# Transposes two sets behind the scores, a second probability buffer, the network's end in the next chunk, and x reloaded in halves

## The chip, the core and the metric

The kernel runs on one core of a Trainium2 chip. The core has a matrix engine (TensorE, PE in the profile), VectorE (DVE), ScalarE (ACT), GpSimd (POOL), SyncE (SP), whose queue issues the DMAs here, and 16 DMA engines. Each engine works through its own instructions in order; they meet at semaphores. Matrix results go to PSUM, all else lies in SBUF. The metric is the device time of one execution in microseconds (us).

## What is computed

A transformer block on x of 4 sequences x 1024 positions x 256, float32: attention with 16 query heads of 128 and 4 key/value heads (values of 16), rotary embedding, a mask that leaves 64 near keys and the 32 front ones, then a network 256 to 1024 to 256 whose weights are dequantised from 4 bits with a low-rank part. A normalisation stands before and behind each.

```python
q = apply_rope((x @ wq).reshape(B, S, N_HEAD, DQK), cos, sin)
k = apply_rope((x @ wk).reshape(B, S, N_KV_HEAD, DQK), cos, sin)
scores = jnp.einsum('bhqd,bhkd->bhqk', q, k) / np.sqrt(DQK).astype(np.float32)
attn = jax.nn.softmax(scores + mask[None, None, :, :], axis=-1)
out = jnp.einsum('bhqk,bhkd->bhqd', attn, v)          # then out @ wo
...
x2 = jax.nn.relu(x1 @ w_up + b_up + x1 @ w_up_lora_a @ w_up_lora_b)
y2 = x2 @ w_down + b_down + x2 @ w_down_lora_a @ w_down_lora_b
...
x = x + _layernorm(attention(_layernorm(x)))
x = x + _layernorm(network(_layernorm(x)))
```

## The kernel before

The 4096 positions are cut into **8 chunks** of 512. Two chunks make a sequence; an even chunk (half 0) starts one and copies the front keys and values anew, so its key and value windows take more DMAs (6 instead of 4 for the keys of a group, 8 instead of 4 or 6 for a part of the values). The first and last chunk have bodies of their own (FIRST, FINAL); the six between run in a loop of two bodies (MIDDLE, `over_chunks`).

A chunk has **16 slots**, one per set of scores: 4 groups of heads x 4 sets. In slot n PE does the scores of set n (`scores`), the transposes of the probabilities of set n-1 (`transposes`), the product with the values for set n-2 (`values`), and then the jobs that the table JOBS lists for that slot. Around the scores the other engines run in a fixed order:

- DVE: maxima of set n (`maxima`), low half of the probabilities n-1 (`prob_low`), sum of the value parts n-2, every fourth time the division (`normalise_heads`), rotations that are waiting (`flush`), then its share of the jobs.
- ACT: high half n-1 (`prob_high`), four exponentials of set n (`exp`), then its share of the jobs.
- `exp` of set n needs the transposes of set n-1, as there is one buffer `prob`. The scores of set n need `exp` of n-2 (two PSUM buffers). The transposes of a set also need `prob_low` of the set before it, as there is one PSUM buffer `ps_t`.

**Jobs.** "rope" is a projection tile of q or k: PE's product, ACT swaps the halves (`turned`, two buffers, so tile n needs tile n-2 rotated), POOL multiplies by the sines (L1139), DVE by the cosines (L1002), and the sum is made by DVE (`rotate`, L1011) or, for the nine tiles in ON_POOL, by POOL (L1183). A q group must be rotated, and a key group copied into windows by DMA (`key_pairs`), when the scores of that group begin: group g at slot 4g. "ot" transposes the attention heads once DMAs have moved them (`move_heads`), "wo" is the output projection with a normalisation and a residual add on POOL (`residual`, x in `x1`), "xa" transposes the normalised result (`normalise_x1`, L823), "up" 0 to 7 and "down" 0 to 3 are the network; POOL adds the residual at its end (`finish`) and SP stores it (`store`). "xn", "vt" and "vw" prepare the next chunk's x and values. LAST marks a job for the chunk before, NOW for this one, NEXT for the next. The jobs' PSUM banks are four in a ring, each claimed when the fourth job back is done with it.

A normalisation is a chain over engines: DVE takes statistics (`ln_stats`, L928 to L938), POOL the power -1/2 and the shift (`power`, L1165 and L1169), ACT or DVE applies it. For x of the next chunk that is `stats_x` and `power_x` (slot 7), `normalise_x` (slot 9); for x1 it is `stats_x1` and `power_x1` (end of slot 5, slot 6) and `normalise_x1` (end of slot 6).

SP's queue is one list per chunk: windows, heads, loads and stores, each behind its wait, so that whatever stands behind an unfinished wait is late, too.

## Time and profile before

| | |
|---|---|
| median of 3 runs | 894.02 us (890.78 to 894.36) |
| profiled execution | 893.05 us |
| its span, first to last instruction | 891.3 us |
| PE busy | 770.2 us, 86% |
| DVE, ACT, POOL busy | 588.7 (66%), 553.9 (62%), 471.3 (53%) |
| mean granted clock of PE | 0.941 |
| longest waits of PE | transposes for exp 37.7 us, scores for key windows 12.6 us |
| reload of x, 512 KB | 3.6 us from issue to landing |
| heads' move, 128 KB each | 2.4 us from issue to landing |

Busy time is the time with an instruction in work. PE's clock has two levels, 1.2 and 2.4 GHz; a granted clock of 1.00 in a window is the upper one all through, 0.50 the lower. A row of a window gives its length, then for PE, PE's weight loads, DVE, ACT and POOL the busy us with the number of instructions, then the granted clock, the DMA engines' busy share and GB/s. A timeline row gives an instruction's start and length, and in brackets how long its engine stood idle before it and what ended that. Neighbouring rows of one engine can overlap a little, since instructions are pipelined: the next one's start tells what one of them really takes.

### The profile page before, as it was taken

How to read it: one execution, taken by the hardware profiler on the slowest of the kernel's cores; microseconds unless marked ns; L12 is line 12 of the kernel's file. 1: busy time of each engine (PE TensorE's matmuls, PEld its weight loads, DVE VectorE, ACT ScalarE, POOL GpSimd, SP SyncE). 2: the span in 40 equal slices, each digit the busy share in tenths (PEclk: the TensorE clock that was granted, in tenths of full speed). 3: DMA queues.
4: the chain of work that ended last, by engine and by line, in shares of the span. 5: the costliest groups of instructions: out<-in, count | busy, mean ns of one | idle time of the engine just before them, and what ended most of it. 6: DMA issues, size and time to landing. Idle time of an engine off the chain costs nothing.

```text
span 891.3 us, 18249 instructions
## 1 busy us (share of the span) xinstructions
PE 770.2 (86%) x5922; PEld 669.7 (75%) x5922; DVE 588.7 (66%) x1289; ACT 553.9 (62%) x1274; POOL 471.3 (53%) x444
## 2 busy tenths in 40 slices
PE   5778699799978998899978998989978999889666
PEld 3557577688866896788867886778957888779566
DVE  5577557876667666786667765786676766776444
ACT  3565457667657666686566665776675676776232
POOL 1544324775537654676546754575546764576121
PEclk9899799999989999999988999999998999999778
DMA  6341103200251012300143002400143001400100
GB/s 204 84 105 23 49 2 79 61 2 13 40 116 31 2 25 70 72 2 13 35 90 61 2 14 68 86 1 13 19 98 66 4 15 37 90 2 13 48 1 24
DMA packets 133393, 39.67 MB, mean 45 GB/s; under 512 B 117264, under 2 KB 131488, under 8 KB 133296
## 3 DMA queue, kind: packets, MB, share of 16 engines
q1 hardware_dynamic: 133296, 38.44, 18.9%
q8 instruction: 53, 0.87, 0.4%
q14 instruction: 44, 0.36, 0.1%
HBM read 15.11 MB, written 4.19 MB: 22 GB/s over the span
## 4 chain that ended last, share of the span: by engine, by line
PE 38%; DVE 19%; ACT 16%; issue 15%; POOL 5%; SPq 4%; DMA 2%; DVEq 0%; ACTq 0%; POOLq 0%
PE ring L566 27%; PE ps_s L529 4%; ACT turned L782 4%; DVE nmax L883 3%; ACT prob L756 3%; ACT turned L781 3%; ACT scratch L823 2%; DVE st L928 2%; DVE qrot L1002 2%; PE ps_t L539 2%; DVE p_l L887 2%; DVE xa L948 1%; POOL rstd L1165 1%; DVE osum L898 1%; ACT scratch L807 1%
## 5 line engine op out<-in xcount | busy, mean ns | idle before, releaser
L1139 POOL TENSOR_TENSOR turned<-turned,cs 128x512 f32<-128x512 f32 x160 | 205.9, 1295 | 181.3 <-ACT turned L782 180.6
L756 ACT ACTIVATE prob<-ps_s,nmax 128x128 f32<-128x128 f32 x512 | 146.3, 370 | 113.9 <-DVE nmax L883 113.8
L1002 DVE TENSOR_TENSOR qrot<-ring,cs 128x512 f32<-128x512 f32 x128 | 88.3, 690 | 106.0 <-ACT turned L782 105.7
L781 ACT ACTIVATE turned<-ring 64x512 f32<-64x512 f32 x160 | 95.2, 595 | 100.2 <-PE ring L566 86.7
L529 PE MATMUL ps_s<-kall,qrot 128*128 128x128 f32 x1024 | 143.7, 284 | 0.0
L529 PEld LDWEIGHTS ps_s<-kall,qrot 128*128 128x128 f32 x1024 | 128.3, 195 | 0.5
L1165 POOL TENSOR_TENSOR rstd<-vareps,minus_half 128x2 f32<-128x2 f32 (+1 forms) x56 | 42.1, 752 | 159.2 <-DVE vareps L938 159.2
L566 PE MATMUL ring<-xt_h,wq_h 128*128 128x512 f32 x256 | 115.7, 452 | 8.6 <-DVE xt_l L1022 3.9
L539 PE MATMUL ps_t<-id,prob 128*128 128x128 f32 x512 | 81.8, 284 | 37.9 <-ACT prob L756 37.7
L566 PE MATMUL ring<-xt_l,wq_h 128*128 128x512 f32 x256 | 107.5, 420 | 0.0
L566 PE MATMUL ring<-xt_h,wq_l 128*128 128x512 f32 x256 | 106.8, 417 | 0.0
L763 ACT ACTIVATE p_h<-ps_t 128x512 f16<-128x512 f32 x128 | 76.4, 597 | 41.0 <-PE ps_t L539 39.2
L1183 POOL TENSOR_TENSOR qrot<-qrot,turned 128x512 f32<-128x512 f32 x72 | 94.9, 1318 | 12.6 <-issue 9.4
L883 DVE TENSOR_REDUCE nmax<-ps_s 128x4 f32<-128x512 f32 x128 | 87.2, 681 | 20.5 <-PE ps_s L529 15.2
L887 DVE SCALAR_TENSOR_TENSOR p_l<-ps_t,p_h 128x512 f16<-128x512 f32 x128 | 87.3, 682 | 16.5 <-ACT p_h L763 16.5
L782 ACT ACTIVATE turned<-ring 64x512 f32<-64x512 f32 x160 | 94.4, 590 | 1.9
L539 PEld LDWEIGHTS ps_t<-id,prob 128*128 128x128 f32 x512 | 60.7, 145 | 43.9 <-ACT prob L756 43.9
L1144 POOL TENSOR_TENSOR x_l<-scratch,x_h 128x512 fp32r<-128x512 f32 x56 | 73.8, 1329 | 29.7 <-DVE x_h L1034 29.7
L566 PE MATMUL ring<-wdn_h,x_h 128*128 128x256 f32 x256 | 75.2, 294 | 1.9 <-POOL x_l L1144 1.6
L566 PE MATMUL ring<-ot_h,wup_h 128*128 128x256 f32 x256 | 75.2, 294 | 1.7 <-DVE ot_l L1022 1.4
L566 PE MATMUL ring<-ot_l,wup_h 128*128 128x256 f32 x256 | 72.7, 284 | 0.0
L566 PE MATMUL ring<-ot_h,wup_l 128*128 128x256 f32 x256 | 72.5, 283 | 0.0
(114 smaller groups left out, 1739.4 us busy)
## 6 DMA issues: line engine op xcount, KB each, us to landing
kall<-kall SPq DMA_DIRECT2D x160, 64.0 KB, 2.3
vwin<-vnat SPq DMA_DIRECT2D x144, 38.2 KB, 2.0
xa<-in_L_attn_x SPq DMA_DIRECT2D x8, 512.0 KB, 3.8
scratch<-in_L_attn_x SPq DMA_DIRECT2D x8, 512.0 KB, 3.6
out<-scratch SPq DMA_DIRECT2D x16, 256.0 KB, 2.1
scratch<-in_L_attn_wq SPq DMA_DIRECT2D x4, 512.0 KB, 5.5
oall<-oall SPq DMA_DIRECT2D x14, 128.0 KB, 2.4
cs<-in_tables SPq DMA_DIRECT2D x2, 512.0 KB, 8.2
```

The costliest lines, as they stand in the source:

```text
L529: mm = pe.matmul(to[:, k, :], qrot[:, g % 2, blk, :, :].rearrange("p r q -> p (r q)"), keys(g, s, k), start=False, stop=True, skip_group_c ...
L539: e = pe.transpose(ps_t[:, k * P:(k + 1) * P], prob[:, k, :], id32[:, :])
L566: mm = pe.matmul(to, a[pa], b[pb], start=first and i == 0 and j == 0, stop=last and i == len(terms) - 1 and j == len(PASSES) - 1)
L756: e = nc.scalar.activation(prob[:, k, :], ps_s[n % 2][:, k, :], ACT.Exp, bias=nmax[:, n % 2, k:k + 1])
L763: nc.scalar.activation(p_hl[0][:, m % 2, :], ps_t[:, :], ACT.Copy, scale=PSCALE).then_inc(ph_done, 1)
L781: nc.scalar.activation(turned[0:64, n % 2, :], ps[64:128, :], ACT.Copy)
L782: nc.scalar.activation(turned[64:128, n % 2, :], ps[0:64, :], ACT.Copy).then_inc(swapped, 1)
L883: V.tensor_reduce(nmax[:, n % 2, :], ps_s[n % 2][:, :, :], AX_X, ALU.max, negate=True).then_inc(max_done, 1)
L887: V.scalar_tensor_tensor(p_hl[1][:, m % 2, :], ps_t[:, :], PSCALE, p_hl[0][:, m % 2, :], ALU.mult, ALU.subtract).then_inc(pl_done, 1)
L1002: V.tensor_tensor(rotated(n), in_blocks(tile, ring[bank][:, :]), in_blocks(tile, cs[:, (half + label) % 2, 0, :]), ALU.mult).then_inc(take ...
L1139: G.tensor_tensor(turned[:, n % 2, :], turned[:, n % 2, :], cs[:, (half + label) % 2, 1, :], ALU.mult).then_inc(sin_done, 1)
L1183: G.tensor_tensor(rotated(n), rotated(n), in_blocks(ROPE_ORDER[n], turned[:, n % 2, :]), ALU.add).then_inc(rot_done, 1)
```

## The change

1. **Lag.** In slot n PE now does the transposes of set n-2 and the values of n-3, with `prob_high`, `prob_low`, `sum_parts` and `normalise_heads` moved along. `prob` has two buffers, and `exp` of set n needs the transposes of n-2.
2. **Jobs.** up 7, down 2 and down 3 are done one chunk later (label OLD) in slots 0 to 2; up 4 to 6, down 0 and down 1 move back to slots 11 to 14. ot, wo, xa, up 0 to 3 come one slot later, k2 moves from slot 0 to 3, k3 from 2 to 7. x1's statistics and powers come one slot later as well, x's don't. The second chunk has a body of its own (SECOND), FINAL does all of the network's end in slots 11 to 14.
3. **SP's queue.** The key windows of group 1 come at the start of a chunk; x1 is reloaded in two halves, the first ahead of the values; the store of the second half moves to the next chunk.
4. **Setup.** `dna_t`, the transposed low-rank weights, goes into `scratch`, and its first transposes move from slot 4 to slot 10.

```diff
 JOBS = {
-    0: [(NOW, rope("q", 1, 1)), (NOW, rope("k", 2))],
-    1: [(NOW, rope("q", 1, 2))],
+    0: [(OLD, ("up", 7)), (NOW, rope("q", 1, 1))],
+    1: [(OLD, ("down", 2)), (NOW, rope("q", 1, 2))],
+    2: [(OLD, ("down", 3)), (NOW, rope("q", 1, 3))],
+    3: [(NOW, rope("q", 2, 0)), (NOW, rope("k", 2))],
+    4: [(LAST, ("ot", 0)), (LAST, ("ot", 1)), (NOW, rope("q", 2, 1))],
+    5: [(LAST, ("wo", 0)), (LAST, ("wo", 1)), (NOW, rope("q", 2, 2))],
     6: [(NOW, rope("q", 2, 3))],
-    7: [(NOW, rope("q", 3, 0)), (LAST, ("xa", 0)), (LAST, ("xa", 1))],
-    8: [(NOW, rope("q", 3, 1)), (LAST, ("up", 0)), (LAST, ("up", 1))],
+    7: [(NOW, rope("q", 3, 0)), (NOW, rope("k", 3))],
+    8: [(NOW, rope("q", 3, 1)), (LAST, ("xa", 0)), (LAST, ("xa", 1))],
+    9: [(LAST, ("up", 0)), (LAST, ("up", 1)), (NOW, rope("q", 3, 2))],
...
-    14: [(LAST, ("down", 2)), (LAST, ("down", 3)), (NEXT, rope("q", 0, 3)), (NEXT, ("vw", 0))],
+    14: [(LAST, ("up", 5)), (LAST, ("up", 6)), (NEXT, rope("q", 0, 3)), (NEXT, ("vw", 0))],
...
+LAST_OF_FINAL = {11: [("down", 0)], 12: [("down", 1), ("up", 4)], 13: [("up", 5), ("up", 6), ("up", 7)],
+                 14: [("down", 2), ("down", 3)]}
...
-        prob = sb("prob", [P, 4, KEYS])
+        prob = sb("prob", [P, 2, 4, KEYS])
...
+            def reload_x(c, f, body=None):
+
+                held(sp, x1_free, 1 if body == SECOND else c * 2 - 2 + f)
+                sp.dma_start(x1[:, 2 * f:2 * f + 2, :], x_v[bass.ds(c - 1, 1), :, 2 * f:2 * f + 2, :].rearrange("a p t d -> p (a t) d")
+                             ).then_inc(ld_x1[f], 16)
...
                     scores(c, n, body, half, seq)
-                    if body != FIRST or n >= 1:
-                        transposes(c, n - 1, body)
                     if body != FIRST or n >= 2:
-                        values(c, n - 2, body, half, seq)
+                        transposes(c, n - 2, body)
+                    if body != FIRST or n >= 3:
+                        values(c, n - 3, body, half, seq)
...
                 act.wait_ge(max_done, sets(c, n))
-                if not (isinstance(c, int) and c == 0 and n == 0):
-                    act.wait_ge(t_done, sets(c, n - 1))
+                if not (isinstance(c, int) and c == 0 and n < 2):
+                    act.wait_ge(t_done, sets(c, n - 2))
...
-                    if n == 6 and body != FIRST:
+                    if n == 7 and body != FIRST:
                         normalise_x1(c, 0)
                         normalise_x1(c, 1)
...
-                    if n == 6 and body != FIRST:
+                    if n == 7 and body != FIRST:
                         stats_x1(c, 1)
                     if n == 7 and body != FINAL:
                         stats_x(c, NEXT)
...
-                    if n == 5 and body != FIRST:
+                    if n == 6 and body != FIRST:
                         stats_x1(c, 0)
...
                     if n == 7 and body != FINAL:
                         power_x(c, NEXT)
-                    if n == 6 and body != FIRST:
+                    if n == 7 and body != FIRST:
                         power_x1(c, 1)
```

Three places in the order of instructions matter. The first is **POOL in the middle of a chunk**, from the rotation of a q tile over the powers to the next sines (`rstd` of width 2 is x1's, of width 4 the next x's; `turned` is a sine product, `qrot` a rotation; REGISTER_ALU and ISA rows do no work on data). Before, slots 6 and 7:

```order
L1183 TENSOR_TENSOR qrot<-qrot,turned 128x16x32
L1165 TENSOR_TENSOR rstd<-vareps,minus_half 128x2
L1169 TENSOR_TENSOR nmr<-minus_mean,rstd 128x2
L1136 REGISTER_ALU
L1139 TENSOR_TENSOR turned<-turned,cs 128x512
L1183 TENSOR_TENSOR qrot<-qrot,turned 128x16x32
L1164 ISA
L1165 TENSOR_TENSOR rstd<-vareps,minus_half 128x4
L1136 REGISTER_ALU
L1139 TENSOR_TENSOR turned<-turned,cs 128x512
```

Now, slot 7:

```order
L1200 TENSOR_TENSOR qrot<-qrot,turned 128x16x32
L1181 ISA
L1182 TENSOR_TENSOR rstd<-vareps,minus_half 128x4
L1182 TENSOR_TENSOR rstd<-vareps,minus_half 128x2
L1186 TENSOR_TENSOR nmr<-minus_mean,rstd 128x2
L1154 REGISTER_ALU
L1157 TENSOR_TENSOR turned<-turned,cs 128x512
```

The power of x1's second half stood a slot ahead of x's; now it stands behind it, with the sines of two tiles behind both.

The second is **DVE in the same place**: before, slot 7, from the cosines of q(2,3) on.

```order
L1002 TENSOR_TENSOR qrot<-ring,cs 128x16x32
L882 REGISTER_ALU
L883 TENSOR_REDUCE nmax<-ps_s 128x4
L887 SCALAR_TENSOR_TENSOR p_l<-ps_t,p_h 128x512
L898 TENSOR_REDUCE osum<-ps_v 128x68
L942 REGISTER_ALU
L928 BN_STATS st<-xa 128x6 x4
```

Now, slot 7:

```order
L898 TENSOR_REDUCE nmax<-ps_s 128x4
L902 SCALAR_TENSOR_TENSOR p_l<-ps_t,p_h 128x512
L913 TENSOR_REDUCE osum<-ps_v 128x68
L943 BN_STATS st<-scratch 128x6 x2
L311 REGISTER_ALU
L947 BN_AGGR mv<-st 128x2 x2
L949 REGISTER_ALU
L951 TENSOR_SCALAR minus_mean<-mv 128x2
L953 TENSOR_SCALAR vareps<-mv 128x2
L957 REGISTER_ALU
L943 BN_STATS st<-xa 128x6 x4
```

Both statistics now follow one another in one slot, and the next maxima stand behind both.

The third is **SP at the start of an even chunk**. Before, from the heads' move on (`oall`), the key windows of group 1 (`kall`) stood behind more values (`vwin`):

```order
L377 DMA oall<-oall 64x8x64 x2
L365 DMA vwin<-vnat 32x3x204 x4
L325 REGISTER_ALU
L330 DMA kall<-kall 128x4x32 x4
L334 DMA kall<-kall 128x4x32 x2
```

Now they open the chunk, with the load of x and the first half of x1 (`scratch`) behind them and the values after that:

```order
L337 DMA kall<-kall 128x4x32 x4
L341 DMA kall<-kall 128x4x32 x2
L323 DMA xa<-in_L_attn_x 128x4x256
L448 DMA scratch<-in_L_attn_x 128x2x256
L372 DMA vwin<-vnat 32x3x204
```

The group's windows have moved from behind the heads and eight more window copies to the front.

## Rows read from the trace of the kernel before

**Rows 1.** Waits of PE: who waited for whom, us in total, times, longest.
```profile
PE ps_t L539 <- ACT prob L756: 37.7, 27, 2.4
PE ps_s L519 <- DMA kall<-kall: 12.6, 4, 4.0
...
PE ring L610 <- DMA oall<-oall: 8.5, 4, 4.2
```

**Rows 2.** Windows of one slot: us, busy us by engine (xcount), PEclk, DMA.
```profile
134.34:138.92 4.58, 4.58 (x36) 3.86 (x35) 3.19 (x7) 3.84 (x10) 2.31 (x3) 1.00 0.39 59
143.50:146.69 3.19, 3.19 (x29) 2.73 (x29) 1.72 (x3) 2.82 (x5) 2.06 (x2) 1.00 0.71 205
357.79:362.62 4.83, 4.39 (x45) 3.70 (x45) 2.85 (x5) 3.88 (x10) 3.76 (x3) 1.00 0.47 77
362.62:368.96 6.34, 6.20 (x52) 5.64 (x52) 5.87 (x15) 3.84 (x9) 3.17 (x3) 1.00 0.59 140
187.29:193.32 6.03, 6.03 (x54) 5.57 (x53) 5.16 (x9) 5.34 (x14) 5.00 (x4) 1.00 0.00 0
325.40:334.76 9.36, 9.36 (x81) 8.74 (x81) 5.84 (x14) 3.21 (x8) 3.05 (x3) 1.00 0.19 30
```

**Rows 3.** Windows, slots 0 to 4, second to eighth chunk.
```profile
138.92:164.87 25.95, 23.49 (x194) 19.88 (x193) 20.27 (x41) 18.36 (x42) 13.26 (x11) 1.00 0.46 104
236.28:268.58 32.30, 26.72 (x192) 22.53 (x191) 20.91 (x44) 19.23 (x45) 14.75 (x13) 0.89 0.42 98
...
sum 206.99, PE 176.21 PEld 148.88 DVE 144.01 ACT 131.79 POOL 99.15; mean PE 25.17 PEld 21.27 DVE 20.57 ACT 18.83 POOL 14.16
```

**Rows 4.** Windows, slot 5 to the first up, third and fourth chunk.
```profile
268.58:287.20 18.62, 14.86 (x120) 11.83 (x119) 14.00 (x40) 15.16 (x34) 13.96 (x16) 1.00 0.20 31
368.96:388.45 19.49, 15.96 (x122) 13.08 (x121) 14.65 (x42) 15.31 (x34) 14.42 (x18) 0.91 0.09 14
```

**Rows 5.** Timeline of SP queue, third chunk: start us, us, operation.
```profile
251.01 1.32 SPq L377 DMA_DIRECT2D oall<-oall  x2
```

**Rows 6.** Windows, granted clock around waits.
```profile
254.00:258.00 4.00, 3.72 (x22) 3.12 (x22) 3.41 (x7) 2.75 (x8) 2.61 (x3) 0.57 0.40 68
262.00:266.00 4.00, 4.00 (x32) 3.94 (x32) 1.71 (x4) 1.64 (x5) 0.23 (x1) 0.68 0.59 169
278.00:282.00 4.00, 2.82 (x22) 2.13 (x22) 3.26 (x10) 3.94 (x10) 3.25 (x6) 1.00 0.58 89
382.00:386.00 4.00, 3.75 (x22) 3.02 (x21) 2.52 (x8) 3.86 (x10) 2.88 (x4) 0.75 0.00 2
```

**Rows 7.** Timeline of PE, fourth chunk: start us, us, operation [idle before].
```profile
385.09 0.28 PE L525 MATMUL ps_s<-mband,id 128*128 128x128 bf16 x2 [0.26 <-POOL qrot L1183]
```

**Rows 8.** Timeline of DVE, fourth chunk.
```profile
379.65 0.74 DVE L928 BATCH_NORM_STATS2 st<-scratch 128x6 f32<-128x256 f32 x2
...
384.97 1.39 DVE L928 BATCH_NORM_STATS2 st<-xa 128x6 f32<-128x256 f32 x4
```

**Rows 9.** Timeline of POOL, fourth chunk.
```profile
379.28 1.27 POOL L1183 TENSOR_TENSOR qrot<-qrot,turned 128x512 f32<-128x512 f32 x1
381.46 0.71 POOL L1165 TENSOR_TENSOR rstd<-vareps,minus_half 128x2 f32<-128x2 f32 x1 [0.91 <-DVE vareps L938]
...
387.18 1.02 POOL L1165 TENSOR_TENSOR rstd<-vareps,minus_half 128x4 f32<-128x4 f32 x1 [2.15 <-DVE vareps L938]
```

**Rows 10.** Timeline of ACT, fourth chunk.
```profile
381.28 2.29 ACT L823 ACTIVATE scratch<-scratch,nmr,rstd 128x256 f32<-128x256 f32 x4
```

**Rows 11.** Timeline of PE, first chunk.
```profile
57.78 0.38 PE L519 MATMUL ps_s<-mfull,id 128*128 128x512 bf16 x1 [2.93 <-issue]
...
72.39 1.10 PE L654 MATMUL ring<-scratch 128*128 128x512 f32 x2 [3.23 <-DVE scratch L979]
```

**Rows 12.** Page, costliest groups: busy us, mean ns of one.
```profile
L763 ACT ACTIVATE p_h<-ps_t 128x512 f16<-128x512 f32 x128 | 76.4, 597 | 41.0 <-PE ps_t L539 39.2
...
L887 DVE SCALAR_TENSOR_TENSOR p_l<-ps_t,p_h 128x512 f16<-128x512 f32 x128 | 87.3, 682 | 16.5 <-ACT p_h L763 16.5
```

More of the change, by code:

```diff
@@ L96 @@
 LN = 3
-FIRST, MIDDLE, FINAL = "first", "middle", "final"
+FIRST, SECOND, MIDDLE, FINAL = "first", "second", "middle", "final"
 def jobs_of(body, slot):
     found = [j for j in JOBS[slot] if not (body == FIRST and j[0] == LAST)
-             and not (body == FINAL and j[0] == NEXT)]
+             and not (body in (FIRST, SECOND) and j[0] == OLD) and not (body == FINAL and j[0] == NEXT)]
+    if body == FINAL and slot >= min(LAST_OF_FINAL):
+        found = [(LAST, job) for job in LAST_OF_FINAL.get(slot, [])]
     if body == FIRST:
@@ L241, in build @@
         ld_x = sem("x_loaded")
-        ld_x1 = sem("x_reloaded")
+        ld_x1 = [sem(f"x_reloaded{f}") for f in range(2)]
         ld_cs = [sem(f"tables{i}_loaded") for i in range(HALVES)]
@@ L446, in body_of @@
                 more_values(c, 2, half, seq)
-                key_pairs(c, 1, half)
                 more_values(c, 3, half, seq)
@@ L688, in _ @@
             over_chunks(pe, body_of)
+            transposes(NC - 1, SLOTS - 2, FINAL)
+            values(NC - 1, SLOTS - 3, FINAL, 1, NC // 2 - 1)
             transposes(NC - 1, SLOTS - 1, FINAL)
-            for m in (SLOTS - 2, SLOTS - 1):
-                values(NC - 1, m, FINAL, 1, NC // 2 - 1)
+            values(NC - 1, SLOTS - 2, FINAL, 1, NC // 2 - 1)
+            values(NC - 1, SLOTS - 1, FINAL, 1, NC // 2 - 1)
             for plan in epilogue:
```

74 lines of the change are left out of this document (37 added, 37 removed).

## The prediction

> **What bounds the kernel now.** TensorE (PE) carries eight chunks of 16 slots. I first read the list of who waits for whom on PE: the transposes of the probabilities wait 37.7 us in all for ScalarE's exponentials, the scores 12.6 us for key windows copied by DMA, the head transposes 8.5 us for their DMA [rows 1]. Then I cut the trace at the first scores of each slot. A slot with nothing but attention and one projection tile takes 3.19 us, one with two tiles 4.58, head transposes and a tile 4.83 of which PE is busy 4.39, output projection and a tile 6.34, two "up" jobs and a tile 6.03, two "down" jobs, a tile and the small value transposes 9.36 [rows 2]. So a projection tile costs 1.39, an up (6.03-3.19)/2 = 1.42, a down about 2.86 (0.45 of that slot being the value transposes). PE is the limit where slots run at these lengths; what matters is where they don't.
>
> That is in two places of a chunk. I write S0, S5 and so on for the time at which a slot's scores start. **Slots 0 to 4** hold 4.58 + 3.19 + 4.58 + 4.39 + 6.34 = 23.08 us of PE work. In the seven chunks from the second on they took 206.99 us [rows 3], 7 x 23.08 = 161.6 of it work: **45.4 us are lost**, about 9 in each chunk that starts a sequence (even chunks) and 3 to 5.6 in the others. **From S5 to the first up** are 14.0 us of work (3.19 + 3.19 + about 4.5 + 3.17), and it takes 18.6 (even) or 19.5 (odd) [rows 4]: 4.6 to 5.5 lost per chunk.
>
> **The lag of two sets.** Before, transposes of set n-1 in slot n need exp n-1. Afterwards transposes n-2 need exp n-2, long done. But they also need the low probabilities of set n-3, which VectorE (DVE) writes right after the maxima of set n-1, and that order is not moved. One exp batch takes 1.14 us behind the maxima, the low part 0.6. So a wait caused by a late DVE shrinks by about 0.6 us and doesn't vanish. Where exp itself is late, it goes. In slots 0 to 2, where two or three of these waits stand, another edit helps more: up 7, down 2 and down 3 of the older chunk bring 1.42 + 2.86 + 2.86 = 7.1 us of PE work there that DVE and ScalarE hardly feel, and take the same from slots 12 to 14, which had no waits. PE work as a whole is unchanged.
>
> **The start of a chunk.** In even chunks the SyncE queue is on the path: the heads' move, two copies, was issued from 251.0 to 252.3 [rows 5] and takes 2.4 us to land (table above), the key windows of group 1 stood behind it and behind four more copies. Afterwards those windows come before. The queue then has to wait for the values of set 13 (about S0 + 2.0, one slot later than before): eight copies at 0.65 us, as in [rows 5], to S0 + 7.2, six key copies to 11.2, two loads to 12.4, then the next eight, which need the values of set 15 (S0 + 4.61 + 6.05 + about 2 = 12.7) and end at 17.9; heads' move issued by 19.2 and landed by 21.3. The head transposes come at 4.61 + 6.05 + 6.05 + 4.58 + 1.7 = 23.0. That is a slack of 1.7 us, and both DMA waits go. With them goes low clock: in the window after the first one the granted clock averages 0.57, that is mostly the lower level, 1.2 GHz [rows 6].
>
> What is left in slots 0 to 5: down 3's normalisation and final add on GpSimd (POOL) now fall into slot 3, ahead of the two sine products; POOL's rotation of q(2,0) then ends near S3 + 9.9, DVE turns k2 and splits the heads to 11.7, and the output projection, ready at 10.6, waits **1.1 us**. I take 1.3 per chunk with small change, 2.3 in the second chunk, whose slots 0 to 2 hold one tile each. Gain: 45.4 - 6 x 1.3 - 2.3 = **35.3 us**. Ends: 28 if the slack above is used up in each even chunk, 40 if nothing is left over.
>
> **The middle of a chunk.** Slot n of the new order is slot n-1 of the old from the output projection on, so the odd chunk's rows from S5 = 368.96 serve as the new slots 6 to 8. Three things differ. k3 joins slot 7. The statistics of the next x, in slot 7 as before, now come directly behind the second half of x1's statistics, which moved from slot 6 into 7. And on POOL the power for x stands ahead of the power for x1's second half, so that half waits for all of x's statistics. Step by step, in the clock of [rows 7 to 10]:
> - POOL ends the rotation of q(2,3) at 379.28 + 1.27 = 380.55. Scores of set 8 need it (they waited for such a rotation before, too, 0.26 us [rows 7]); PE is there at 377.4. Wait: 3.2.
> - DVE: x1's second half from 379.65 to 381.3, then x's, some 2.1 us long (from 384.97 to the power's start at 387.18), to 383.4 [rows 8, 9]. POOL: x's power takes 1.0, to 384.45, x1's 0.95, to 385.4 [rows 9]; before, it was through at 382.4.
> - ScalarE normalises the second half, four tiles taking 2.29 [rows 10] and so two 1.1, to about 386.5; PE's xa 1 ends at 387.0.
> - POOL's sines of q(3,0) and k3 (1.3 each) and the rotation follow to 389.25. ScalarE's turn of q(3,1) needs that rotation (two buffers): to 390.45. The heads of xa 0 take it to 391.05 and DVE's rest to **391.8**, when up 0 can start; slot 9 now begins with up 0, where slot 8 used to have a tile in front of it.
>
> S6 to up 0 is 391.8 - 368.96 = 22.85 us for 14.05 us of work, against 19.5 from S5 before: 3.35 worse, 3.65 in an even chunk, where the same chain starts 0.5 earlier but 18.6 is to be beaten. That is 6 x 3.5 = **21 us** given back in the six chunks that have a next x. The last chunk has none: 0.1.
>
> **The clock there** is a cost that no row of before shows for this pattern. Three waits of 3.2, 2.4 and 3.0 us follow one another. After one of the longest waits for exp (2.4 us, [rows 1]) the clock averaged 0.75 in a window of 4 us, which is 1.0 us lost; around the same wait in another chunk it stayed at 1.00 [rows 6]. The first two slow stretches end in waits and are hidden, the third delays. Ends: 0, and 3.0 us more per chunk than before (the two windows at an even chunk's start, 0.57 and 0.68, lose (0.43 + 0.32) x 4 = 3.0); I take 1.0, what the one wait cost, 6.5 us in all with half a us in the last chunk.
>
> The Trainium skill, "TensorE: Matmul & The Clock Gate", section "HAM oscillation — how this bites in real kernels", says that waits which come back in every tile make the array pay the change of clock each time. The even chunks' start agrees (0.57), the chunk that stayed full after 2.36 us doesn't. [...]
>
> **The ends.** First chunk: k2 leaves slot 0 and k3 slot 2, so the weight splits behind them come some 3 us earlier, and the 2.93 us wait for key windows goes; the first up weights still wait for a load and for DVE (3.23 us) [rows 11]. I take -4, between 0 and -7. Tail: the last set's transposes now need the low part of set 14, made after the last exp: 0.60 + 0.68 us [rows 12], +1.3. Reloading x in halves, one more store position and one DVE buffer less cost nothing: each half is asked for 10 us or more before the residual add, hidden behind slots 3 and 4. Without that cover a load (3.6 us in the table above) would stand ahead of that add.
>
> **Sum** against the profiled execution's 893.05: -35.3 + 21 + 0.1 + 6.5 - 4 + 1.3 = -10.4. That execution is 1.0 below the median of the runs, 894.02, so **883.6 us**.
>
> **Rivals.** (1) *The middle costs no more than before*: the chain is as long as I say only if DVE, ScalarE and POOL are each late in turn; the 14.05 us of work could fit into 19 us if the low clock and POOL's lateness of the earlier slots shrink with the waits. For it: all three engines are idle at times there. Against: every step has its own row. Without 21 + 6.5: 856; half of it, 870. (2) *Slower through the clock*: the waits hold the array at 1.2 GHz behind slot 5's wait and in slots 8 and 9. Without any clock cost I forecast 877.1, so it decides from (894.0 - 877.1) / 6 = 2.8 us per chunk more than before; with 3.0 us in slots 8 and 9 and 1.1 at slot 5 (its wait once more) it is 877.1 + 6 x 4.1 = 902. For it: three waits within 15 us, no row has that. Against: two of the three slow stretches end in a wait. (3) *The lag does little*: DVE's lateness holds transposes in slots 0 to 4, too, 10 us of the gain fall away: 893.5. Against: those slots now have 7 us more of PE work. (4) *The queue still binds* in the even chunks, 3 x (2.6 + 1.6 + 3.0) us of waits and clock: 905.
>
> **How the numbers follow.** Forecast 0.52 (its own range 873 to 892), (1) 0.18, (2) 0.15, (3) 0.10, (4) 0.05. The range of 8 in 10 reaches down into the first rival and up towards the clock rival: 862 to 899. 0.5% (4.5 us) is about what can be told from no change here. Faster by more: 0.46 of the forecast, all of (1), 0.03 of (3) = 0.67. Within: 0.06, 0.07 of (2), 0.07 of (3) = 0.20. Slower: 0.13.
>
> **What the profile will show.** Right, if: S0 to S6 is near 33.3 us in all chunks from the third on, with no wait for the heads' DMA or group 1's key windows; scores of set 8 wait some 3 us for a rotation on POOL; the second xa job and up 0 wait some 2.5 to 3 us each; S6 to up 0 is 22 to 24.5 us; the wait of transposes for exp is gone and a smaller one for the low part stands in its place. Wrong, if S6 to up 0 stays near 19 us (then 856 to 870), if the heads still come late, or if clock windows of 0.5 fill slots 9 and 10.

## The result

| | kernel before | kernel after |
|---|---|---|
| median of 8 runs | 893.74 us (890.78 to 894.64) | 887.79 us (882.34 to 889.02) |
| ratio | | 0.9919 (95% interval 0.9891 to 0.9947) |
| profiled execution | 893.05 us | 882.81 us |
| span | 891.3 us | 881.0 us |
| mean granted clock | 0.941 | 0.945 |

The change makes the kernel 6 us faster. The forecast was 883.6 us, the sum for the profiled execution -10.4 us; that execution came out 10.3 us shorter in span. The median is 4 us above the forecast: the eight executions of the new kernel lie in two groups (882.3 to 882.8 and 887.5 to 889.0), the profile is of the quicker one, and a profile of the slower one is among the experiments.

Who waited for whom on PE, kernel after (us in total, times, longest):

```profile
PE ring L578 <- DVE ot_l L1037: 28.7, 16, 2.8
PE ps_t L551 <- DVE p_l L902: 13.5, 13, 3.9
...
PE ps_s L537 <- issue: 6.7, 4, 2.9
PE ps_s L531 <- DMA kall<-kall: 5.8, 4, 3.5
PE ps_s L537 <- POOL qrot L1200: 5.8, 2, 2.9
PE ps_s L531 <- POOL qrot L1200: 5.8, 2, 2.9
PE ring L622 <- DMA oall<-oall: 4.5, 2, 3.8
...
PE ps_s L531 <- issue: 2.8, 1, 2.8
```

The list answers to [rows 1]. The 37.7 us for exp are gone; 13.5 us for the low probabilities stand in their place. New at the top is a wait of the network and the output projection for rests that DVE makes (28.7 us), and one of the scores of set 8 for rotations on POOL, 2.85 to 2.88 us in each of seven chunks, which the list spreads over four lines (two of them put down to "issue").

Slots 0 to 5 in the second, third, fifth and last chunk (the rows answer to [rows 3], with one slot more):

```profile
137.14:164.07 26.93, 25.10 (x215) 21.42 (x215) 21.16 (x43) 19.90 (x47) 14.57 (x12) 1.00 0.43 95
230.92:264.03 33.11, 31.82 (x273) 28.51 (x273) 23.44 (x52) 21.34 (x50) 17.65 (x16) 1.00 0.41 96
...
430.29:464.18 33.89, 32.07 (x273) 28.51 (x273) 22.63 (x51) 20.19 (x48) 16.43 (x15) 1.00 0.39 90
...
728.45:761.51 33.06, 31.73 (x275) 28.48 (x274) 23.50 (x52) 21.75 (x51) 18.30 (x17) 1.00 0.33 70
sum 226.36, PE 216.15 PEld 192.51 DVE 161.22 ACT 147.77 POOL 121.40; mean PE 30.88 PEld 27.50 DVE 23.03 ACT 21.11 POOL 17.34
```

PE is now busy in 216.15 of 226.36 us, at the upper clock throughout, where it was busy in 176.21 of 206.99. From the scores of set 6 to the first up, third, fourth and last chunk (answers to [rows 4]):

```profile
264.03:286.73 22.70, 15.77 (x120) 13.41 (x119) 16.08 (x45) 16.28 (x36) 16.71 (x19) 0.92 0.07 11
362.25:384.81 22.56, 15.86 (x122) 13.49 (x121) 15.94 (x44) 16.27 (x36) 16.56 (x19) 0.92 0.02 4
761.51:781.22 19.71, 15.62 (x122) 13.46 (x121) 14.09 (x35) 16.16 (x36) 15.59 (x18) 0.91 0.03 5
```

The same work takes 22.6 us where the next x has to be prepared beside it and 19.7 us in the last chunk, which has no next x.

**The whole difference in five stretches.** Times are starts of PE instructions in the two traces. The change moves 8.94 us of work per chunk out of the third stretch into the first (up 7, 1.42; two downs, 5.72; one slot's attention, 3.19 - 1.39 = 1.80), 1.80 only into the second chunk. S6 is the mark after the change where S5 was it before.

| stretch | before | after | moved | difference | forecast |
|---|---|---|---|---|---|
| to the second chunk's start | 138.92 | 137.14 | 0 | -1.8 | -4 |
| S0 to S5 or S6, 7 chunks | 206.99 | 226.36 | +55.44 | -36.1 | -35.3 |
| from there to up 0, 7 chunks | 134.05 | 155.30 | 0 | +21.2 | +21.1 |
| up 0 to next S0, 6 chunks | 314.12 | 262.42 | -53.64 | +1.9 | +6.0 (clock) |
| last up 0 to the end | 97.22 | 99.78 | -1.80 | +4.4 | +1.8 |
| sum | | | | -10.3 | -10.4 |

### The profile page after: what moved, and what is told of

It is laid out like the page before. It is cut to its first block, busy times and chain, and to the rows that moved or that the text cites. A ratio compares the mean times of both kernels' runs of the same rounds, so it can differ in the third digit from the quotient of the medians.

```text
span 881.0 us, 17859 instructions
## 1 busy us (share of the span) xinstructions
PE 758.6 (86%) x5922; PEld 667.1 (76%) x5922; DVE 584.8 (66%) x1289; ACT 552.5 (63%) x1274; POOL 467.8 (53%) x443
## 4 chain that ended last, share of the span: by engine, by line
PE 46%; ACT 17%; DVE 17%; issue 10%; POOL 5%; DMA 2%; SPq 2%; ACTq 0%; DVEq 0%; POOLq 0%
PE ring L578 32%; PE ps_s L541 6%; ACT turned L796 5%; ACT prob L770 4%; ACT turned L795 3%; DVE nmax L898 3%; PE ps_t L551 3%; ACT scratch L837 3%; DVE st L943 3%; DVE qrot L1017 2%; POOL rstd L1182 2%; DVE p_l L902 2%; POOL qrot L1200 1%; DMA kall<-kall 1%; SPq L337 1%
## 5 line engine op out<-in xcount | busy, mean ns | idle before, releaser
L541 PE MATMUL ps_s<-kall,qrot 128*128 128x128 f32 x1024 | 146.0, 287 | 0.0
L541 PEld LDWEIGHTS ps_s<-kall,qrot 128*128 128x128 f32 x1024 | 130.1, 197 | 0.6
L578 PE MATMUL ring<-xt_h,wq_h 128*128 128x512 f32 x256 | 110.4, 431 | 6.7 <-DVE xt_l L1037 4.0
L1182 POOL TENSOR_TENSOR rstd<-vareps,minus_half 128x2 f32<-128x2 f32 (+1 forms) x56 | 41.9, 752 | 138.5 <-DVE vareps L953 138.5
L578 PE MATMUL ring<-xt_l,wq_h 128*128 128x512 f32 x256 | 103.8, 406 | 0.0
L578 PE MATMUL ring<-xt_h,wq_l 128*128 128x512 f32 x256 | 103.4, 404 | 0.0
L578 PE MATMUL ring<-ot_h,wup_h 128*128 128x256 f32 x256 | 79.0, 309 | 19.4 <-DVE ot_l L1037 19.4
L551 PE MATMUL ps_t<-id,prob 128*128 128x128 f32 x512 | 81.5, 284 | 14.1 <-DVE p_l L902 13.5
L578 PE MATMUL ring<-ot_l,wup_h 128*128 128x256 f32 x256 | 75.7, 296 | 0.0
L578 PE MATMUL ring<-ot_h,wup_l 128*128 128x256 f32 x256 | 75.5, 295 | 0.0
L551 PEld LDWEIGHTS ps_t<-id,prob 128*128 128x128 f32 x512 | 62.9, 147 | 15.6 <-issue 15.5
```

What stands on the lines that cost most here:

```text
L541: mm = pe.matmul(to[:, k, :], qrot[:, g % 2, blk, :, :].rearrange("p r q -> p (r q)"), keys(g, s, k), start=False, stop=True, skip_group_c ...
L551: e = pe.transpose(ps_t[:, k * P:(k + 1) * P], prob[:, m % 2, k, :], id32[:, :])
L578: mm = pe.matmul(to, a[pa], b[pb], start=first and i == 0 and j == 0, stop=last and i == len(terms) - 1 and j == len(PASSES) - 1)
```

## The experiments

Sums over the same stretches tell most of them apart ("start" is S0 to S6, for kernels with the old jobs S0 to S5; "middle" from there to up 0; "rest" up 0 to the next S0). Each kernel's ratio is to the kernel before, timed on the same chip. The three sums come from one profiled execution each, which need not lie at the median: that of m3_k3_slot6 took 903.5 us, 4.4 above it.

| kernel | start | middle | rest | median | ratio (95%) |
|---|---|---|---|---|---|
| before | 207.0 | 134.1 | 314.1 | 893.7 | 1 |
| b_keys_first | 209.4 | 133.8 | 314.3 | 896.3 | 1.0020 (1.0007 to 1.0034) |
| b_lag2 | 229.1 | 144.8 | 309.3 | 918.2 | 1.0283 (1.0248 to 1.0318) |
| b_lag2_keys | 217.4 | 148.7 | 309.1 | 911.5 | 1.0192 (1.0171 to 1.0213) |
| j_jobs_only | 231.9 | 158.0 | 265.0 | 892.3 | 0.9993 (0.9974 to 1.0011) |
| a_lag1 | 226.2 | 159.7 | 265.6 | 889.5 | 0.9964 (0.9948 to 0.9980) |
| a_keys_back | 265.0 | 151.9 | 265.4 | 922.1 | 1.0309 (1.0280 to 1.0339) |
| after | 226.4 | 155.3 | 262.4 | 887.8 | 0.9919 (0.9891 to 0.9947) |
| m1_pool_order | 226.7 | 143.1 | 258.3 | 867.3 | 0.9705 (0.9691 to 0.9719) |
| m2_stats_later | 226.4 | 138.5 | 260.4 | 863.8 | 0.9667 (0.9654 to 0.9680) |
| m3_k3_slot6 | 226.3 | 174.3 | 263.3 | 899.1 | 1.0062 (1.0046 to 1.0077) |
| m4_rotate_first | 227.6 | 138.9 | 260.7 | 865.1 | 0.9680 (0.9665 to 0.9696) |
| m5_tiles_first | 218.8 | 156.1 | 262.1 | 876.4 | 0.9805 (0.9788 to 0.9821) |

### The middle: POOL's order, then the place of the statistics

```diff
                     if n == 7 and body != FIRST:
                         power_x1(c, 1)
                     for plan in slots[n]:
                         item(c, plan, half)
+                    if n == 7 and body != FINAL:      # stood ahead of power_x1
+                        power_x(c, NEXT)
```

> The kernel after, with one change: in slot 7 POOL computes the power for the next x behind the sines of the slot's tiles and not ahead of them. In the trace of the kernel after (chunk 4) POOL stands idle for 2.65 us, to 376.47, until DVE has the statistics of x, while the turned halves of q(3,0) lie there from 375.77 on; sines, rotation, ScalarE's turn of q(3,1), the heads and rests of xa and up 0 hang on it. Theory A (POOL's order holds up the chain): the rotation of q(3,0) ends some 1.8 us earlier, up 0's wait falls from 2.85 to about 1.1 us in six chunks, 10 us less and 0 to 6 us of low clock on top: ratio to the kernel before 0.975 to 0.982. Theory B (PE's two earlier waits and DVE, which is late anyway, set the chain's end): up 0 still waits over 2.3 us, ratio 0.990 to 0.993.

Measured: ratio 0.9705, better than expected. POOL's timeline in the middle of the fourth chunk, kernel after:

```profile
372.57 1.25 POOL L1200 TENSOR_TENSOR qrot<-qrot,turned 128x512 f32<-128x512 f32 x1
376.47 1.69 POOL L1182 TENSOR_TENSOR rstd<-vareps,minus_half 128x4 f32<-128x4 f32 x2 [2.65 <-DVE vareps L953]
378.23 0.20 POOL L1186 TENSOR_TENSOR nmr<-minus_mean,rstd 128x2 f32<-128x2 f32 x1
378.38 2.50 POOL L1157 TENSOR_TENSOR turned<-turned,cs 128x512 f32<-128x512 f32 x2
380.84 1.28 POOL L1200 TENSOR_TENSOR qrot<-qrot,turned 128x512 f32<-128x512 f32 x1
```

and the same place of m1_pool_order:

```profile
370.93 0.19 POOL L1186 TENSOR_TENSOR nmr<-minus_mean,rstd 128x2 f32<-128x2 f32 x1
371.07 2.51 POOL L1157 TENSOR_TENSOR turned<-turned,cs 128x512 f32<-128x512 f32 x2
373.55 1.00 POOL L1182 TENSOR_TENSOR rstd<-vareps,minus_half 128x4 f32<-128x4 f32 x1
374.53 1.26 POOL L1200 TENSOR_TENSOR qrot<-qrot,turned 128x512 f32<-128x512 f32 x1
```

The idle 2.65 us in front of the powers is gone; sines run while DVE makes the statistics of x. The middle shrinks by 12.2 us over the chunks, and the rest by 4.1 us. From up 0 to the end of slot 9, where low clock follows up 0's wait (shown below), it is 4.4 us less over six chunks. Theory A stands; B falls.

```diff
-                    if n == 7 and body != FINAL:
-                        stats_x(c, NEXT)
                     items(c, slots[n], half, seq)
+                    if n == 8 and body != FINAL:
+                        stats_x(c, NEXT)              # POOL's power_x likewise, behind slot 8's items
```

> The kernel after, with the statistics of the next x taken by DVE behind the items of slot 8 (was: ahead of those of slot 7) and their power on POOL behind the items of slot 8. Theory A (statistics of x and their power are the chain in the middle): POOL is free from 375.2 on instead of 378.4, up 0 comes as soon as PE has the slot's attention: its wait of 2.85 us falls under 0.5 in six chunks, 15 us less, and slot 9 takes 6.0 us in all chunks instead of 10.4 in four of them, for the low clock goes too (1.5 us in each of four): ratio to before 0.968 to 0.976. Theory B (the work only moves: normalising x then comes late for the first transposes of x in slot 10, or DVE is late for scores 10): the same microseconds appear at slot 10, ratio 0.988 to 0.994.

Measured: 0.9667, a little better than theory A's range. The middle's sum falls from 155.3 to 138.5 us: 19.73 to 19.93 us per chunk, the last chunk's 19.7. So the statistics of the next x and their power, at that place, were the whole surplus of the other chunks over the last one. Against the kernel before (134.1) 4.4 us are left, which no run takes apart. Part of the surplus does move, as theory B has it, but a small part (some 4 us in six chunks): slot 11 takes 7.35 to 7.56 us instead of 6.85, since x is normalised later and its rests with it ("xt_l" waits 7.0 us in all, 4.0 in the kernel after). **This kernel beats both**: 863.8 us.

```diff
-    6: [(NOW, rope("q", 2, 3))],
-    7: [(NOW, rope("q", 3, 0)), (NOW, rope("k", 3))],
+    6: [(NOW, rope("q", 2, 3)), (NOW, rope("k", 3))],
+    7: [(NOW, rope("q", 3, 0))],
```

> The kernel after, with the tile k3 in slot 6 instead of slot 7. Theory A (chain of statistics and POOL): one sine of 1.28 us goes from in front of the rotation of q(3,0) to in front of that of q(2,3), for which scores 8 wait 2.88 us: the wait at scores 8 grows by 1.3, that of up 0 shrinks by 1.3, time within 0.5% of the kernel after (ratio to before 0.988 to 0.996). Theory C (k3, which the change put into slot 7, is what lengthens the middle): up 0's wait falls by over 1.3 us and scores 8's doesn't grow, 7 x 1.3 to 7 x 3 us less: ratio 0.968 to 0.982.

Measured: 1.0062, 11 us slower than after in the medians; both theories missed. PE's waits in the fourth chunk:

```profile
382.04 0.39 PE L537 MATMUL ps_s<-mband,id 128*128 128x128 bf16 x2 [5.93 <-POOL qrot L1200]
...
389.32 0.66 PE L634 MATMUL ring<-id,scratch 128*128 128x128 f32 x4 [1.80 <-ACT scratch L837]
...
393.39 0.38 PE L578 MATMUL ring<-ot_h,wup_h 128*128 128x256 f32 x1 [1.72 <-DVE ot_l L1037]
```

Scores 8 wait 5.93 us instead of 2.88, so 3.05 more, not 1.3, and up 0 1.1 less. POOL takes a slot's sines together ahead of the rotation of the slot's first tile, and here DVE and ScalarE, too, do k3 ahead of what the power of x1 needs. The place of k3 is not what lengthens the middle; slot 7 is the better one.

### The start: three parts that hang on one another

```diff
-                    if body != FIRST or n >= 2:
-                        transposes(c, n - 2, body)
-                    if body != FIRST or n >= 3:
-                        values(c, n - 3, body, half, seq)
+                    if body != FIRST or n >= 1:
+                        transposes(c, n - 1, body)
+                    if body != FIRST or n >= 2:
+                        values(c, n - 2, body, half, seq)
...
-                    act.wait_ge(t_done, sets(c, n - 2))
+                    act.wait_ge(t_done, sets(c, n - 1))
```

> The kernel after, with transposes of set n-1 and values of set n-2 in slot n, as before the change; all else (job order, queue order, two probability buffers) stays as after. Prices the lag alone. Theory A (the lag takes real waits away): the transposes wait for exponentials again, some of the 37.7 us of before: 8 to 20 us slower than the kernel after, ratio to before 1.000 to 1.014. Theory D (with 7 us of network work in slots 0 to 2, the lag does little, DVE's low part binds as late as exp did): within 4 us of the kernel after, ratio 0.988 to 0.997; since the values then come a slot earlier, DMA of values and heads have more room.

Measured: 0.9964 against 0.9919 and 0.9904 for the kernel after in its two measurements, so the lag is worth some 4 to 5 us; the 95% intervals (0.9948 to 0.9980 against 0.9891 to 0.9947 and 0.9871 to 0.9937) only just miss each other. The transposes wait for exp again:

```profile
PE ring L578 <- DVE ot_l L1034: 25.3, 16, 2.8
PE ps_t L551 <- ACT prob L768: 21.1, 14, 2.2
```

but the start of the chunks takes 226.2 us, as with the lag (226.4). The lag gives nothing there. Its gain is in the middle (159.7 against 155.3), where transposes of set 6 wait 1.69 us for exp, and, in the two profiles, at the start of the fifth chunk, whose first scores wait 4.45 us (4.28 in j_jobs_only, which has a lag of one, too) instead of 1.61. The kernel after waits there for a key window; for the other two the profile names nobody, so the cause stays open. The ratio itself lies in theory D's range, at its upper edge.

```diff
-                key_pairs(c, 1, half)
                 if body != FINAL:
                     load_x(c, True)
...
                 more_values(c, 2, half, seq)
+                key_pairs(c, 1, half)
                 more_values(c, 3, half, seq)
```

> The kernel after, with the key windows of group 1 issued on the SyncE queue where they stood before the change: behind the heads' move and the third quarter of the value windows, instead of first. Theory E (the queue's order is part of the gain at a chunk's start): the scores of set 4 wait again for those windows in even chunks, 2 to 3 us plus low clock, 3 x 2 to 3 x 5 us: 6 to 15 us slower than after, ratio to before 0.998 to 1.010. Theory F (the seven us of network work in slots 0 to 2 hide the windows wherever they stand): no such wait, within 3 us of after, ratio 0.988 to 0.996.

Measured: 1.0309, 34 us slower than after, more than twice the upper end of theory E. SP's queue in the fifth chunk of a_keys_back (S0 at 447.09):

```profile
458.11 0.39 SPq L448 DMA_DIRECT2D scratch<-in_L_attn_x  x1
461.34 0.65 SPq L372 DMA_DIRECT2D vwin<-vnat  x1
...
467.30 1.32 SPq L384 DMA_DIRECT2D oall<-oall  x2
468.75 2.59 SPq L372 DMA_DIRECT2D vwin<-vnat  x4
471.46 2.70 SPq L337 DMA_DIRECT2D kall<-kall  x4
```

and what PE does then:

```profile
477.36 0.61 PE L531 MATMUL ps_s<-mfull,id 128*128 128x512 bf16 x1 [7.19 <-DMA kall<-kall]
```

The queue stands from 458.5 to 461.3: the copies wait for the values of set 15, which with the lag of two come in slot 2, and slots 1 and 2 are now longer by network jobs. The keys are issued 24.4 us behind S0; before the change it was 18.6 (458.99 - 440.39). In the kernel after, scores of set 4 are due 21.3 us behind S0 in such a chunk. Each chunk pays, not those alone that start a sequence: 2.2 to 8.4 us, 38.6 in all (265.0 - 226.4).

```diff
+                key_pairs(c, 1, half)
                 if body != FINAL:
                     load_x(c, True)
...
-                key_pairs(c, 1, half)
```

(in the kernel before)

> The kernel before, with one change: the key windows of group 1 are issued first on the SyncE queue in each chunk. Theory E: of slots 0 to 4 the 12.6 us of waits for key windows go, but the heads' move comes up to 4 us later and the head transposes wait for it more than the 8.5 us of before; net -3 to +6 us, ratio 0.996 to 1.007. Theory G (the queue order alone is the gain, jobs and lag add nothing): -7 us or more, ratio under 0.992.

Measured: 1.0020, within theory E's range. Its mechanism holds in part: the waits for key windows go from 12.6 to 4.1 us, but what takes their place is 12.9 us for value windows, which the theory didn't name; the waits for the heads only grow from 8.5 to 9.2 us.

b_lag2 is the kernel before with the opposite of a_lag1's diff and with `prob` doubled; b_lag2_keys has b_keys_first's edit on top.

> The kernel before, with the lag of two sets and the second probability buffer alone (and, so that the buffer fits, the first chunk's factor rows in the scratch area and their transposes later, as in the kernel after); jobs and queue order of before. Theory A: the 37.7 us of waits for exp shrink to 10 to 15, but the values of the chunk before are ready one slot later (3 to 4.6 us), and so are the value copies, heads' move and key windows behind them on the queue: head transposes wait 3 to 5 us more in seven chunks. Together -5 to +12 us, ratio 0.994 to 1.013: the lag does not pay without the jobs moved into slots 0 to 2. Theory H (the lag is the gain by itself): ratio 0.992 or less.

Measured: 1.0283, 24 us slower, twice as much as theory A's upper end. PE's waits:

```profile
PE ps_t L539 <- DVE p_l L890: 28.8, 26, 2.9
PE ring L610 <- DMA oall<-oall: 28.6, 8, 4.1
PE ring L622 <- ACT scratch L825: 17.7, 13, 6.7
```

Of the 37.7 us for exp, 28.8 come back as waits for the low half. Then the heads: 28.6 us where it was 8.5. And the middle is longer (144.8 against 134.1), with the second xa waiting for ScalarE. In the third chunk (S5 at 271.87) this comes from DVE's order, not from late heads: x1's first statistics start 6.6 us behind S5 (6.8 before), but the division of the heads, which the lag moves from slot 5 to slot 6, now stands ahead of the second ones:

```profile
282.24 0.77 DVE L922 TENSOR_TENSOR oall<-osum,rsum 128x256 f32<-128x256 f32 x1
282.94 0.74 DVE L931 BATCH_NORM_STATS2 st<-scratch 128x6 f32<-128x256 f32 x2
```

They start 11.1 us behind S5, where it was 10.2 (278.74 - 268.58).

> The kernel before, with the lag of two sets and the key windows of group 1 first on the queue, but with the old job order. Theory I: the key windows' waits go, but the head transposes in slot 3 still wait for values of set 15, which come in slot 2, and their copies: 28.6 us of waits for heads' DMA stay or grow; 905 to 918, ratio 1.012 to 1.028. Theory K (lag and queue order are enough): ratio 0.990 or less.

Measured: 1.0192. Theory I's mechanism and range hold: 34.8 us of waits for the heads, the longest 6.3.

The last corner is the kernel after with a_lag1's and a_keys_back's edits together.

> The kernel after, with both the lag of one set and the key windows of group 1 back in their old place on the queue: of the change's three parts at the chunk's start only the moved jobs (network's end into slots 0 to 2, output projection a slot later) are left. Theory I (the parts hold each other up: with two network jobs more in slots 0 to 2 the values of set 15 come 7 us later than before, so everything on the queue behind their copies does, too, and keys have to stand ahead of them; a lag of one brings the values a slot earlier): the wait for group 1's key windows is some 3 to 4.6 us shorter in every chunk than the 7.2 us with lag 2, so 12 to 25 us faster than the lag-2 kernel with the old queue order (922): 897 to 910, ratio 1.003 to 1.018, slower than before. Theory J (the moved jobs carry the gain): ratio under 0.996.

Measured: 0.9993, faster than theory I allowed and slower than J's bound. The start takes 231.9 us, so the moved jobs alone give 207.0 + 55.4 - 231.9 = 30.5 of the 36.1 us; what they win there is given back in the middle (158.0 against 134.1). My range for it was derived from a_keys_back by 3 to 4.6 us per chunk; in fact the start is 4.7 us per chunk shorter (265.0 - 231.9 = 33.1 over seven). In the fifth chunk the keys are issued at 458.02, S0 + 18.4 (S0 is 439.60), as before the change (18.6) and 6 us sooner than in a_keys_back. So the premise that the moved jobs bring the values 7 us later is wrong for a lag of one. This corner also holds x1's reload in halves, the store's new place and the setup's edit; no run takes these alone.

The eight corners, ratio to before:

| | lag 1, keys late | lag 1, keys first | lag 2, keys late | lag 2, keys first |
|---|---|---|---|---|
| old jobs | 1 | 1.002 | 1.028 | 1.019 |
| new jobs | 0.999 | 0.996 | 1.031 | 0.992 |

Keys first is worth next to nothing by the old lag (+0.2%, -0.3%) and 3.8% by the new one with the new jobs. The lag costs 1.7 to 3.2% in three of four places and gains 0.4% in the one that was chosen. No run has the lag of one with the middle of m1_pool_order or m2_stats_later, so whether the lag still pays in the quickest kernel is not known.

### The clock behind the wait

> The kernel after, unchanged, for a second profiled execution. Its eight timed runs lie at 882.3 to 882.8 (three) and 887.5 to 889.0 (five), and the first profile is of the quicker group. Theory L (low clock): in an execution of the slower group chunks 2 and 6 have the 1.5 us of low clock in slot 9 too, or a later slot has it; the chunks differ from those of the first profile by 1.5 us steps and no wait for a DMA grows. Theory M (DMA): slots 4 and 15, where PE waits for key windows of the next chunk's first group and for the heads' DMA, are longer by 2 us or more in one to three chunks; the clock of slot 9 is as in the first profile. If this execution is of the quicker group too (span 881), its slots agree with the first profile's within 0.5 us per chunk and the difference stays open.

Measured: 886.82 us median (882.35 to 887.51), ratio 0.9904 (0.9871 to 0.9937); the profiled execution has a span of 884.8 and is of the slower group. Length of slot 9, from the second chunk to the seventh:

| chunk | 2nd | 3rd | 4th | 5th | 6th | 7th |
|---|---|---|---|---|---|---|
| after, span 881.0 | 10.55 | 9.02 | 10.55 | 10.57 | 10.40 | 9.05 |
| after_again, span 884.8 | 10.59 | 9.07 | 10.49 | 10.43 | 11.76 | 10.56 |

Theory L holds in the main; of the two chunks that it names (2 and 6 counted from 0, the third and the seventh) only the seventh changes, the third stays at 9.07, and the sixth loses more than before. 2.9 of the 3.8 us are in slot 9 of the sixth and seventh chunk; another 0.5 is in the fifth's slots 0 to 5. The waits for DMAs are the same within 0.3 us in each line of the list. The windows from up 0's wait on, kernel after, third chunk and fourth (the wait, then up 0 to the end of slot 9):

```profile
282.20:286.70 4.50, 1.70 (x23) 1.58 (x20) 2.81 (x6) 3.33 (x9) 3.12 (x3) 1.00 0.11 17
286.70:291.10 4.40, 4.37 (x31) 3.92 (x32) 4.02 (x10) 2.94 (x9) 1.93 (x2) 1.00 0.51 76
380.20:384.80 4.60, 1.76 (x23) 1.64 (x21) 2.89 (x6) 3.41 (x9) 3.19 (x3) 0.99 0.10 15
384.80:390.60 5.80, 5.79 (x30) 5.38 (x30) 4.02 (x10) 3.02 (x9) 2.55 (x2) 0.71 0.23 35
```

and after_again, sixth chunk:

```profile
587.30:593.70 6.40, 6.40 (x28) 6.20 (x29) 3.74 (x10) 2.96 (x9) 2.52 (x2) 0.53 0.20 31
```

The same wait of 2.85 us, with the same work before and behind it, ends at full clock (4.4 us for the work), at 0.71 (5.8 us) or at 0.53 (over 6.4 us). Which of them it is differs from one execution to the next, and that is the larger part of what lies between the two groups. What decides it stays open. In m2_stats_later the wait is 0.54 us in the fourth chunk and the clock is 1.00 behind it:

```profile
377.20:383.00 5.80, 5.80 (x44) 5.35 (x45) 5.48 (x17) 2.60 (x9) 2.27 (x2) 1.00 0.22 33
```

Its five runs lie within 1.3 us of each other (863.35 to 864.65), the eight of after within 6.7. A shorter wait can bring low clock as well: in m3_k3_slot6 up 0 waits 1.72 to 1.73 us, and in four of six chunks the work behind it, to the end of slot 9, takes 5.9 us instead of 4.3.

### Two more steps that did not pay

```diff
+                    if n == 7 and body != FIRST:
+                        power_x1(c, 0)
+                        power_x1(c, 1)
...
-                    if n == 6 and body != FIRST:
-                        power_x1(c, 0)
```

> The kernel with the statistics of x moved to slot 8 (863.8), and besides POOL's power for x1's first half behind the rotation of q(2,3) instead of ahead of it. In the trace of 863.8 the power of 0.9 us stands between sine and rotation at 366.8, and scores 8 wait 2.89 us for the rotation. Theory (POOL's order is that wait): it shrinks by 1.0 to 1.2 us in seven chunks, 5 to 10 us less: 854 to 859, ratio 0.955 to 0.962. Rival (DVE is late for slot 8 anyhow, so PE waits as long at the next transposes): within 2 us of 863.8, ratio 0.965 to 0.969.

Measured: 0.9680, so the rival's number is right, though not its reason. PE in the fourth chunk:

```profile
366.44 0.28 PE L537 MATMUL ps_s<-mband,id 128*128 128x128 bf16 x2 [1.85 <-POOL qrot L1200]
375.54 0.38 PE L578 MATMUL ring<-ot_h,wup_h 128*128 128x256 f32 x1 [1.60 <-DVE ot_l L1037]
```

Scores 8 wait 1.85 us instead of 2.89, as the theory says, and up 0 waits 1.60 instead of 0.54. What ends the middle is the chain of DVE, ScalarE and POOL, not PE, so an earlier slot 8 on PE is spent again at up 0.

> The kernel m4_rotate_first, and besides slots 5 and 9 begin with their projection tile and not with the output projection or up 0: 1.39 us of PE work under the waits of 1.35 us (slot 5) and 0.5 to 0.7 us (slot 9) for DVE's rests. Theory: both waits go, 7 x 1.35 + 6 x 0.6 = 13 us, less what ScalarE's and DVE's earlier turn and product of the tile add to the chain behind the output projection (0 to 6 us): 7 to 13 us faster than m4. Rival (the output projection's chain is longer by the tile's 1.2 us on ScalarE and 0.7 on DVE, scores 8 and xa wait for it): within 3 us of m4.

```diff
-    5: [(LAST, ("wo", 0)), (LAST, ("wo", 1)), (NOW, rope("q", 2, 2))],
+    5: [(NOW, rope("q", 2, 2)), (LAST, ("wo", 0)), (LAST, ("wo", 1))],
```

(and slot 9 likewise.) Measured: 876.37 us, 11 slower than m4, beyond what the rival allowed. The start gains 8.8 us (218.8 against 227.6), most of the wait at the output projection. The middle loses 17.2:

```profile
PE ps_t L551 <- DVE p_l L902: 31.7, 13, 3.9
PE ring L634 <- ACT scratch L837: 15.2, 15, 7.0
```

DVE's timeline in the fourth chunk shows where it comes from:

```profile
361.01 0.69 DVE L1017 TENSOR_TENSOR qrot<-ring,cs 128x512 f32<-128x512 f32 x1 [1.55 <-ACT turned L796]
361.62 0.75 DVE L943 BATCH_NORM_STATS2 st<-ring 128x6 f32<-128x256 f32 x2
```

DVE's list follows the order of the jobs, so it now waits for ScalarE's turn of q(2,2), which stands behind the exponentials, before it takes the statistics of the output projection. POOL's power, ScalarE's two normalisations and, behind these, the high and low half of the next probabilities all come later. The wait that was filled on PE came back as one of 3.4 us for the low half.

## Why the prediction was right, and where it was not

**Slots 0 to 5, -35.3 forecast, -36.1 measured.** Right in size and in how it splits: 33.1 us per chunk (33.3 forecast), 2.05 us lost in the second chunk (2.3), 1.1 in most others (1.3), 1.9 in the fifth, where a key window of the chunk's own first group is late (1.61 us at S0) and the heads 0.69. The heads' DMA was in time in two of three even chunks, as the slack of 1.7 us has it. I had said that the moved jobs help more than the lag; the runs make it sharper: 30.5 us are the moved jobs', 5.6 the queue's order, the lag gives nothing there. The rival "the lag does little" was right in its name only: the lag gives nothing at the start, but not because DVE's lateness holds the transposes in slots 0 to 4 (of the 13.5 us for the low half only 0.34 lie there in the seven chunks from the second on), and the 10 us that it took off belonged to the jobs.

**The queue.** The prediction counted the keys' place as a part of the gain. It has no price for the old order under the new lag; its rival 4, the new order still binding, stands at 7.2 us in three chunks, and my expectation for a_keys_back at 6 to 15 us in all. With a lag of two the place is a condition: without it the kernel is 34 us slower, in odd chunks as well. What fell short in the expectation was to take the values at their old times; with a lag of two and longer slots the keys behind them are issued 5.8 us later in the fifth chunk (24.4 against 18.6 us behind S0). With a lag of one they aren't (18.4).

**The middle, +21.1 forecast, +21.2 measured.** Up 0 was forecast at 391.8 on the clock of before, which is 385.1 in the trace of after; it started at 384.81. Scores 8: 3.2 forecast, 2.88 measured. Up 0: 3.0 and 2.85. One step was wrong in kind, without a price: the second xa waits 0.28 us, not 2.4. Behind the wait at scores 8 PE ran slot 8's work partly at the lower clock (its eight scores took 1.62 us, those of the next slot 1.11): from the scores to the first xa it took 4.8 us (373.95 to 378.73, granted clock 0.64), where I had 3.2. Low clock took most of the wait's place. The experiments bear out the cause: undoing POOL's order alone (m1) gives back 12.2 of the 21 us in the sums of the middle, moving the statistics as well (m2) 16.8. The last 4.4 us were not taken apart. The first rival (no cost in the middle) falls; with m2 it comes close.

**The clock, +6.5 forecast.** In slot 9 of the profiled execution four of six chunks pay 1.4 to 1.6 us, 6 us in all. The balance of the stretch is only +1.9: PE's idle time in it fell from 4.8 to 3.3 us, and the other 2.5 us lie in shorter busy time, which the prediction didn't have and no run explains. In the slower group slot 9 costs 2.9 us more, and this term, not a wait, is the larger part of the 4 us between the median and the forecast. My own upper end, 3.0 per chunk, is about what the sixth chunk of after_again shows. The Trainium skill, "TensorE: Matmul & The Clock Gate", section "HAM oscillation — how this bites in real kernels", describes a kernel whose DMA waits of some 3 to 5 us come back in every tile, and whose array falls back in each of them. My waits were forecast at 2.4 to 3.2 us, mostly shorter than that, which the prediction should have said. Behind 2.85 us the row at 587.3 looks like that kernel (0.53), the one at 286.7 does not (1.00). The rival of 902 us didn't come.

**The ends.** First chunk -1.8 instead of -4, and not by the mechanism of the forecast. The moved tiles bring the first transposes of the up weights from 72.39 to 70.54 (behind a wait of 3.65 us, where it was 3.23 [rows 11]), but by the first ones of the down weights nothing is left (104.99, before 104.97): in both kernels DVE waits until 102.5 for the load of these weights. The 1.8 us come behind that, where PE's clock rose sooner after a wait of 7.4 us. The windows from these transposes to the end of slot 11, before and after:

```profile
104.97:113.72 8.75, 7.33 (x22) 5.67 (x23) 3.91 (x7) 2.34 (x6) 1.27 (x1) 0.50 0.01 2
104.99:112.07 7.08, 5.51 (x22) 4.46 (x23) 3.81 (x7) 2.23 (x6) 1.26 (x1) 0.77 0.01 2
```

The prediction's term of -4 is thus wrong in its path: it left the load of the down weights out. What it got of it was luck.

**The tail.** +4.4 instead of +1.8 with its share of the clock. From the last scores to the head transposes 13.3 us instead of 10.9; I had counted one low half and one high half, but three steps wait in turn:

```profile
820.16 0.63 PE L551 MATMUL ps_t<-id,prob 128*128 128x128 f32 x4 [1.54 <-DVE p_l L902]
822.92 1.09 PE L551 MATMUL ps_t<-id,prob 128*128 128x128 f32 x4 [1.94 <-DVE p_l L902]
825.78 0.20 PE L567 MATMUL ps_v<-vwin,p_h 128*128 128x51 bf16 x1 [1.49 <-DVE osum L913]
```

Another 1.0 us lies before the last scores and 0.9 behind the head transposes. The two ends were missed by 2.2 and 2.6 us and the clock's balance by 4.1 the other way; that these cancelled in the sum is luck, so that -10.3 for -10.4 says less for the working than its terms do.

## What to carry to other kernels

When work is moved to where an engine waits, follow each engine's list at the place it lands, and at the place where other lists now meet: here 36 us were won at one end of the chunk and 21 given back in the middle, 12 of them by one operation of 1 us on GpSimd that waited for its input ahead of ready work. A deeper software pipeline makes every consumer of the results later, DMA queues among them; price the old queue order with the new times, since an order that is worth nothing today may be a condition tomorrow. And a wait of 3 us on the matrix engine cost its length plus whatever clock it brought, here 0 to 2.7 us, which varied from run to run.
